# Sixty-four expert blocks in four weight buffers: another order of the blocks, and weight loads by row numbers on POOL

### What is the reference?

```python
gate_logits = x @ gate_w + gate_b
topk_vals, topk_idx = jax.lax.top_k(gate_logits, K)      # K = 2 of E = 16
topk_w = jax.nn.softmax(topk_vals, axis=-1)
h = jax.nn.relu(jnp.einsum('bsh,ehf->bsef', x, w1) + b1)
expert_out = jnp.einsum('bsef,efh->bseh', h, w2) + b2
sel = jnp.take_along_axis(expert_out, topk_idx[:, :, :, None], axis=2)
moe = jnp.sum(topk_w[..., None] * sel, axis=2)
```

### What was edited?

The blocks are permuted: the block taken as number b is now the sorted block `column(b)`, so buffer s goes through the sorted blocks 16 s to 16 s + 15 one after another. SyncE's loads are gone. POOL loads each block's weights by an indirect DMA of 128 rows of 8208 bytes, by a table of row numbers that VectorE makes; where the block has the same expert as the one before in the same buffer, the row numbers lie beyond the bound, and the rows are left out. The load of a block waits for the second matmuls of the block four before, not for VectorE's reading of them. Gathers run two blocks ahead, stores five blocks behind, and the 32 count columns beside the blocks come after them.

```diff
-LAG = 6
+LAG = 5
...
-BESIDE_C = 2
...
+        def column(b):
+
+            return b % BS * (MB // BS) + b // BS
...
-            with sp.Fori(0, MB // BS) as i:
-                for s in range(BS):
-                    after(sp, f"block_y{s}", i + 1)
-                    b = i * BS + s
-                    e = sp.value_load(block_e[0:1, bass.ds(b, 1)], min_val=0, max_val=E0 - 1)
-                    sp.dma_start(wexp[:, s, :], a["L0_experts"][bass.ds(e, 1), :, :].rearrange("a p f -> (a p) f")).then_inc(S(f"expert_in{s}"), 16)
...
+            expert_rows = a["L0_experts"].rearrange("e p f -> (e p) f")
+
             def gather_block(b):
                 if b >= BS:
                     pool.wait_ge(S("slots_tr"), b - BS + 1)
-                g.indirect_dma_start(xblk(b % BS), None, Xd, bass.IndirectOffsetOnAxis(ap=token_of[:, b:b + 1], axis=0)).then_inc(S(f"block_in{b % BS}"), 16)
+                c = column(b)
+                g.indirect_dma_start(xblk(b % BS), None, Xd, bass.IndirectOffsetOnAxis(ap=token_of[:, c:c + 1], axis=0)).then_inc(S(f"block_in{b % BS}"), 16)
+
+            def load_weights(b):
+                if b >= BS:
+                    pool.wait_ge(S("slots_yp"), b - BS + 1)
+                c = column(b)
+                g.indirect_dma_start(wexp[:, b % BS, :], None, expert_rows, bass.IndirectOffsetOnAxis(ap=weight_row[:, c:c + 1], axis=0),
+                                     bounds_check=E0 * P - 1, oob_is_err=False).then_inc(S(f"expert_in{b % BS}"), 16)
 
             pool.wait_ge(S("tokens_out"), 16 * 2 * NB)
             pool.wait_ge(S("slot_tables"), 1)
-            for b in range(MB + LAG):
+            for b in range(BS):
+                gather_block(b)
+                load_weights(b)
+            gather_block(BS)
+            gather_block(BS + 1)
+            for b in range(BS, MB + LAG):
                 if b < MB:
-                    gather_block(b)
+                    load_weights(b)
+                if b + 2 < MB:
+                    gather_block(b + 2)
                 if b >= LAG:
                     r = b - LAG
+                    c = column(r)
                     pool.wait_ge(S(f"block_y{r % BS}"), r // BS + 2)
-                    g.indirect_dma_start(Yd, bass.IndirectOffsetOnAxis(ap=result_of[:, r:r + 1], axis=0), yblk(r % BS), None).then_inc(S(f"block_stored{r % BS}"), 16)
-                    if r % 2:
-                        cell_column(Ac, cnt, "cells_c", EARLY_C * WC + r // 2)
-            for j in range((EARLY_C + BESIDE_C) * WC, CH):
+                    g.indirect_dma_start(Yd, bass.IndirectOffsetOnAxis(ap=result_of[:, c:c + 1], axis=0), yblk(r % BS), None).then_inc(S(f"block_stored{r % BS}"), 16)
+            for j in range(EARLY_C * WC, CH):
...
+            blk, again = (all_cs(9)[:, k * MB:(k + 1) * MB] for k in range(2))
...
+            V.tensor_copy(block_e[:, :], blk)
+            link(V.tensor_tensor(again[:, 1:MB], blk[:, 1:MB], blk[:, 0:MB - 1], ALU.is_equal))
+            link(V.memset(again.rearrange("p (s i) -> p s i", s=BS)[:, :, 0:1], 0.0))
+            link(V.scalar_tensor_tensor(out=again, in0=again, scalar=float(4 * E0), in1=blk, op0=ALU.mult, op1=ALU.add))
+            link(V.tensor_scalar(again, again, float(P), -float(2 * N + 1), ALU.mult, ALU.add))
+            link(V.tensor_scalar(weight_row[:, :], again, no_token[:, 0:1], None, ALU.add))
...
-                bias = block_bias(s)
+                bias = block_bias(s * (MB // BS))
...
-                    bias = block_bias(i * BS + s)
+                    bias = block_bias(i + s * (MB // BS))
```

More of the change, by code:

```diff
@@ L167, in program @@
         result_of = sb("result_of", [P, MB], I32)
+        weight_row = sb("weight_row", [P, MB], I32)
         tok_id = sb("tok_id", [TP, NT])
@@ L1393, in _ @@
             et = lambda k: cs[k].rearrange("p (e t) -> p e t", e=E0)
+            all_cs = lambda k: scratch(400 * k, 1, 400)
+            all_et = lambda k: all_cs(k).rearrange("p (e t) -> p e t", e=E0)
             expert = iota_j[0:TP, 0:E0].unsqueeze(2).broadcast_to([TP, E0, NT])
@@ L1397, in _ @@
             link(ins)
-            V.memset(cs[3], 1.0)
+            V.memset(all_cs(3), 1.0)
             link(V.tensor_tensor(cs[2], cs[0], cs[1], ALU.add))
             dve.sem_inc(S("choices"), 1)
-            link(V.memset(et(3)[:, :, 0:1], 0.0))
+            link(V.memset(all_et(3)[:, :, 0:1], 0.0))
             dve.wait_ge(S("gate_exp"), 1)
@@ L1406, in _ @@
             dve.wait_ge(S("ranks"), 1)
-            link(V.tensor_copy(cs[4], bank(1)[0:TP, 0:400]))
-            link(V.tensor_tensor_scan(cs[5], cs[3], cs[4], 0.0, ALU.mult, ALU.add))
+            link(V.tensor_copy(all_cs(4), bank(1)[:, 0:400]))
+            link(V.tensor_tensor_scan(all_cs(5), all_cs(3), all_cs(4), 0.0, ALU.mult, ALU.add))
             link(V.tensor_tensor(cs[6], cs[5], cs[4], ALU.subtract))
-            sm = lambda k: small[0:TP, k, :]
+            sm = lambda k: small[:, k, :]
             mx5_t = lambda k: scratch(4300 + k * NT, 1, NT, TP)
@@ L1414, in _ @@
             smi = small.bitcast(I32)
[L1415 to L1419, removed]
+            link(V.tensor_scalar(sm(0), all_et(5)[:, :, NT - 1], 127.0, None, ALU.add))
+            link(V.tensor_copy(smi[:, 1, :], sm(0)))
+            link(V.tensor_scalar(smi[:, 2, :], smi[:, 1, :], 7, None, ALU.arith_shift_right))
+            link(V.tensor_copy(sm(3), smi[:, 2, :]))
+            link(V.tensor_tensor_scan(sm(4), ones[:, 0:E0], sm(3), 0.0, ALU.mult, ALU.add))
             link(V.tensor_tensor(sm(5), sm(4), sm(3), ALU.subtract))
@@ L1422, in _ @@
             link(V.tensor_tensor(cs[7], cs[6], bank(0)[0:TP, 0:400], ALU.add))
-            link(V.tensor_tensor(et(7), et(7), sm(6).unsqueeze(2).broadcast_to([TP, E0, NT]), ALU.add))
+            link(V.tensor_tensor(et(7), et(7), sm(6)[0:TP, :].unsqueeze(2).broadcast_to([TP, E0, NT]), ALU.add))
             for j in range(2):
@@ L1438, in _ @@
                 dve.wait_ge(S("placed"), j + 1)
[L1439 to L1442, removed]
+            ends = scratch(0, 1, MB * (E0 - 1)).rearrange("p (b e) -> p b e", b=MB)
+            blk, again = (all_cs(9)[:, k * MB:(k + 1) * MB] for k in range(2))
+            link(V.tensor_tensor(ends, iota_j[:, 0:MB].unsqueeze(2).broadcast_to([P, MB, E0 - 1]),
+                                 sm(4)[:, 0:E0 - 1].unsqueeze(1).broadcast_to([P, MB, E0 - 1]), ALU.is_ge))
             link(V.tensor_reduce(blk, ends, AX.X, ALU.add))
-            link(V.tensor_copy(block_e[0:TP, :], blk))
+            V.tensor_copy(block_e[:, :], blk)
[4 more added lines that the diff above has]
+            link(V.tensor_scalar(weight_row[:, :], again, no_token[:, 0:1], None, ALU.add))
             dve.wait_ge(S("slot_tokens"), 1)
```

### What does the profiler show before the change?

One profiled execution on the slowest core, in us unless ns is written; L12 is line 12 of the kernel. 1 busy time (PEld: TensorE's weight loads), 2 busy tenths in 40 slices (PEclk: granted clock), 3 DMA queues, 4 the chain that ended last, 5 costly groups with the idle time before them and its releaser, 6 DMA issues.

```text
span 3105.6 us, 32303 instructions
## 1 busy us (share of the span) xinstructions
PE 2581.9 (83%) x12390; PEld 2184.3 (70%) x12390; DVE 1100.5 (35%) x2568; ACT 426.8 (14%) x751; POOL 1479.2 (48%) x1003
## 2 busy tenths in 40 slices
PE   0058876998997999999994889589999978888698
PEld 0058865877775888888883878578888867776476
DVE  3088874323223220001115000234445354544432
ACT  0000011111111000000000333210001311112222
POOL 2367777777777777777776565673000000000000
PEclk9996767999998999999996999899999989999799
DMA  9966654444433676666664898844434323322000
GB/s 362 351 205 206 171 171 80 81 58 87 75 52 40 130 188 150 147 152 154 154 133 102 276 299 289 227 70 112 112 104 124 114 84 89 96 84 69 31 17 25
DMA packets 238697, 424.92 MB, mean 137 GB/s; under 512 B 136897, under 2 KB 156234, under 8 KB 222666
## 3 DMA queue, kind: packets, MB, share of 16 engines
q1 hardware_dynamic: 108874, 364.30, 37.8%
q0 software_dynamic: 129696, 58.87, 14.4%
HBM read 366.03 MB, written 97.03 MB: 149 GB/s over the span
## 4 chain that ended last, share of the span: by engine, by line
PE 52%; POOL 16%; DVE 12%; DMA 8%; issue 6%; another core or an unknown queue 3%; ACT 2%; SPq 1%; DVEq 0%; POOLq 0%; ACTq 0%
PE PS L918 24%; POOL weight_cells L499 16%; PE PS L1011 7%; DMA big<-in_L_experts 4%; PE PS L728 4%; PE PS L740 3%; PE PS L1087 3%; DMA weight_cells<-wts,addr 2%; PE PS L971 2%; PE PS L979 2%; PE PS L887 2%; PE PS L748 1%; PE PS L721 1%; DVE hid L1257 1%
## 5 line engine op out<-in xcount | busy, mean ns | idle before, releaser
L918 PE MATMUL PS<-big,hid 125*125 125x256 f32 x3750 | 826.6, 381 | 0.5 <-ACT big L669 0.5
L499 POOL DMA_INDIRECT weight_cells<-wts,addr x416 | 667.9, 1605 | 302.4 <-issue 144.2
L918 PEld LDWEIGHTS PS<-big,hid 125*125 125x125 f32 x3750 | 705.6, 189 | 110.6 <-ACT big L669 1.3
L499 POOL DMA_INDIRECT count_cells<-cnt,addr x416 | 667.2, 1604 | 210.8 <-issue 138.6
L849 PE MATMUL PS<-hid,big 128*128 128x32 f32 x832 | 142.4, 343 | 187.8 <-DMA cols<-in_L_cols 103.7
L887 PE MATMUL PS<-big,hid 125*125 125x256 f32 x1250 | 282.3, 386 | 2.8 <-DMA hid<-weight_cells 2.4
L849 PEld LDWEIGHTS PS<-hid,big 128*128 128x128 f32 x832 | 142.6, 269 | 190.8 <-DMA cols<-in_L_cols 103.8
L887 PEld LDWEIGHTS PS<-big,hid 125*125 125x125 f32 x1250 | 238.1, 192 | 39.6 <-issue 2.6
L971 PE MATMUL PS<-hid,big 128*128 128x128 f32 x1024 | 134.7, 287 | 31.9 <-DMA big<-in_L_experts 31.8
L971 PEld LDWEIGHTS PS<-hid,big 128*128 128x128 f32 x1024 | 126.5, 201 | 38.5 <-issue 38.3
L1011 PE MATMUL PS<-big,hid 125*125 125x257 f32 x630 | 146.5, 386 | 0.3 <-DVE big L1520 0.2
(11 more groups left out here) (274 smaller groups left out, 2911.0 us busy)
## 6 DMA issues: line engine op xcount, KB each, us to landing
big<-in_L_experts SPq DMA_DIRECT2D x64, 1026.0 KB, 7.8
hid<-weight_cells SPq DMA_DIRECT2D x100, 500.0 KB, 3.6
weight_cells<-big POOLq DMA_DIRECT2D x25, 1562.5 KB, 38.6
count_cells<-zero_strip SPq DMA_DIRECT2D x25, 1562.5 KB, 8.4
hid<-weight_cells SPq DMA_DIRECT2D x125, 312.5 KB, 2.9
hid<-weight_cells SPq DMA_DIRECT2D x50, 562.5 KB, 3.8
big<-keys SPq DMA_DIRECT2D x26, 1024.0 KB, 4.8
hid<-count_cells SPq DMA_DIRECT2D x50, 500.0 KB, 3.5
```

Of the source, the lines that this page charges most:

```text
L499: g.indirect_dma_start(to, bass.IndirectOffsetOnAxis(ap=addr[:, j:j + 1], axis=0), value[:, j:j + 1], None, compute_op=ALU.add).then_inc(S ...
L918: ins = T.matmul(bank(HB0 + q % HBN)[0:TP, 0:D], ring(k % RING, CHW)[0:TP, (d - lo) * TP:(d - lo + 1) * TP], HOP_IN[h][:, d, 0:D], start=( ...
```

### How fast was the old version?

| what | before |
|---|---|
| median of three runs | 3103.06 us |
| profiled execution: time / span | 3107.37 / 3105.6 us |
| PE busy | 2581.9 us (83%) |
| POOL busy | 1479.2 us (48%) |
| weight loads `big<-in_L_experts` x64 | 1026.0 KB each, 7.8 us from issue to landing (median) |
| stores `expert_results<-hid,result_of` x64 on POOL (L522) | 61.8 us, mean 965 ns |
| count columns `count_cells<-cnt,addr` x416 on POOL (L499) | 667.2 us, mean 1604 ns |
| share of the chain that ended last, L971 / DMA of expert weights | 2% / 4% |

### What was predicted before the run?

POOL was to bound the blocks at 250 us, partly hiding expert changes of 28 us at most: 266 us, 22 us less. With 2 us lost early and regained at the last stores, the kernel takes 3081 us, range 3050 to 3116.

### What happened to the run time?

New time over old: 0.9916, so faster.

The kernel after took 3074.14 us (median of six runs, 3067.32 to 3085.67), the kernel before 3101.64 us (six runs, 3096.17 to 3111.91): ratio 0.9916, 95% interval 0.9891 to 0.9941, a gain of some 27 us.

A forecast was written before the change was run, and what follows sets the result against it.

The forecast's parts named there:

- That the gain lies in the weights' traffic: Expert blocks: 49 us above TensorE's 239 us are weight waits (31.8 us in 28), lesser waits and matmuls at lower clock.
- How many loads stay real: Expert blocks: of 64 weight loads about 17 to 20 stay real, four at the start and some 14 changes of expert.
- That left-out loads don't stop TensorE: Expert blocks: a left-out load only runs through the queue; a gather takes about 6.5 us, a buffer leaves about 7.4 us.
- POOL as the new limit, 3.9 us per block: Expert blocks: gather, store and load at about 1.0 us and 0.3 us each, 3.9 us per block, 250 us in all.
- What the changes of expert cost: Expert blocks: real changes land 8 to 10 us after release, cost about 2 us each, 14 make 28 us at most.
- Start and end: VectorE instructions and a slower first load cost 2 us; a less filled queue gives as much back at the last stores.
- The count columns: After the blocks: 32 columns cost POOL about 65 us more, done near 2170 us, last group wanted only from 2342 us.
- The time: Whole kernel: 3081 us, range 3050 to 3116; faster by over 0.2% 0.70, within 0.2% 0.09, slower 0.21.
- The rival in which a load by row numbers costs POOL 2 us or more: Expert blocks: 4.9 us or more each, stage 314 us, kernel 3129 us; chance of slower by over 0.2% 0.21.

### Why was the prediction right on the time, and where it missed?

**The main cause.** The kernel gained 27 us (0.9916, interval 0.9891 to 0.9941), and some 20 of them because 45 of 64 weight loads of 1 MB no longer move. With all loads made real again and everything else as after the change, the kernel took 3094.7 us instead of 3074.1, and the expert blocks 276.6 us instead of 251.7. With all loads of the kernel before but the first four shrunk to 2 KB and nothing else changed, the blocks took 240.6 us instead of 288.0, TensorE's own time, and the kernel 3055.4 us. So the bytes held up all 47 us of the blocks, 1 MB for every 3.7 us of matmuls, with the DMA engines busy 0.86 of the stretch. The change gets 36 of the 47, as it has a price of its own: three DMAs per block on POOL, and 19 loads that stay real. The other 6 to 7 us of the kernel's gain are there with all loads real (3094.7 us), and there too with nothing but the 32 count columns moved out of the blocks (3094.6 us).

**That the gain lies in the weights' traffic: right.** The waits on weights went from 31.8 us in 28 to 9.1 us in 9, and TensorE's busy time fell by 13.6 us more. The granted clock (0.96, then 0.99) can't be all of these: with all loads real the clock was 0.99 too, and the busy time 251.7 us against 242.6 after the change.

**How many loads stay real: right.** It was put at 17 to 20, four at the start and some 14 changes; the bytes say 45 left out and 19 real, four at the start and 15 changes.

**That left-out loads don't stop TensorE: right, with the landing sized too long.** The prediction let such a load take as long as a gather, 6.5 us, against 7.4 us that a buffer leaves. It lands in 2.1 us, and the buffer leaves 7.5 us.

**POOL as the new limit, 3.9 us per block: right.** The period in the trace is 3.91 us. With 32 columns of counts put back on POOL beside the blocks, TensorE waited 47.1 us for weights at a DMA share of 0.39, the blocks took 306.8 us and the kernel 3126 us, slower than before the change. With only the first four loads real, TensorE kept its 3.73 us per block for about thirty blocks and then took POOL's 3.91; the blocks took 246.2 us.

**What the changes of expert cost: mis-sized.** The prediction took about 2 us for each of 14 changes, 28 us at most, hid a part of them behind POOL's 250 us, and put the blocks at 266 us, 14 us too long. Measured, the 15 changes cost 9.1 us of waits, 0.6 us each: nine made TensorE wait, for 0.2 to 2.1 us, and six didn't. The real loads behind the start add 5.5 us to the blocks (251.7 against 246.2 without them). The landing wasn't the miss: it was put at 8 to 10 us after the release of the slot, and the nine loads landed 7.7 to 10.0 us after it, 6.0 to 8.3 us after POOL's start. The miss lies in adding the two costs, where one feeds on the other. The lateness that POOL has gathered by then covers 7.5 of the 9.1 us of waits, as in the load that came 1.6 us late and stopped TensorE for 1.24 us; while TensorE stops, POOL catches up. So the blocks together take POOL's pace, 64 times 3.91 us or 250 us, and 1.5 us more, where the prediction had 16 us more.

**Start and end: not shown, and missed.** The tables and the first load were to cost 2 us, and the first matmul of the blocks starts at 1702.5 instead of 1700.5 us. But this start lies between 1696.1 and 1713.4 us in the profiled executions of the kernels here, and after the change POOL went from a count column to the first gather with 0.30 us between them, so it didn't wait for the tables. The 2 us can't be put down to them. As much was to come back at the last stores, and nothing did: TensorE waits 28.62 us behind the blocks before and 28.74 us after.

**The count columns: right.** POOL finishes them at 2157.2 us (2170 was predicted, with blocks 14 us longer), and TensorE takes up the last group at 2309 us, without a wait for it in the chain.

**The time.** 3081 us was predicted and 3074.1 measured, a gain of 22 us against 27.5. That it came so near is in part luck. The blocks were to gain 22 us, and they gained 36.3 in the two profiled executions, whose spans differ by 34.1 us; the medians differ by 27.5 us only, since runs of one kernel lie up to 18 us apart and the profiled one of the kernel before was 5.7 us above its median. The rival in which a load by row numbers costs POOL 2 us or more fell at 1.02 us per load. Its outcome is real by another road: with the columns put back a block costs 4.90 us of POOL, and the kernel took 3126 us, where that rival had 4.9 us and 3129. The change avoided this by moving them.

**What stays open.** The profiled blocks are 6.9 us shorter with the columns moved alone (281.1 against 288.0), and that kernel took 3094.6 us (0.9977, interval 0.9959 to 0.9995). But the same kernel with the earlier release, at 279.2 us of blocks, took 3102.1 us on another chip (1.0004, interval 0.9989 to 1.0019). So whether the moved columns are worth 6 us of the whole or none isn't settled. The clock may share in the difference: the matmuls of the stretch took 256.1 us at 0.96 before and 252.5 us at 0.98 with the columns moved. Nor was the new order of the blocks run with SyncE leaving loads out, which would spare POOL its third DMA per block.

**What a landing takes, and who issues.** The page "DMA: Bandwidth & Descriptors" of the Trainium skill, in "Anatomy of one DMA — SWDGE (gpsimd) path", gives a DMA from POOL a fixed 2.0 us, mostly completion. The trace agrees: left-out loads land in 2.1 us (median) although nothing moves, and this is why TensorE didn't wait for one while POOL was at most 3.3 us behind. By the formula in the same section of the Trainium skill 1 MB would take 4.4 us, an estimate from that page; the loads took 8.3 us (median) when all were real, and 6.0 us at the least after the change, so it doesn't hold for a load beside gathers and stores, and the measurement decides. The same page of the Trainium skill, in "Issuing engines are not separate DMA queues", says that DMAs issued by ScalarE, SyncE or POOL run on the same 16 DMA engines. The traces fit this: with all bytes moving and the same early release, the blocks took 276.6 us with POOL issuing the loads and 279.2 us with SyncE.

### What carries over to other kernels?

Where a stretch is bound by bytes that it loads again and again, order the work so that a buffer keeps its data, and leave the load out by an index beyond the bound; asking for the bytes 0.8 us earlier gave 2 us of the blocks and nothing of the whole here, with the DMA engines busy 0.82 to 0.88 of the time. Count the instructions of the engine that issues: a left-out load costs POOL as much as a real one (1.02 us and 0.3 us to the next), and at three per block of 3.73 us POOL is the new limit, so its other work must go elsewhere first. Two costs that share a slack don't add up: here the blocks took 251.7 us, near the pace of the slower engine alone (250 us), and not the 266 us of a sum.

### What was not expected of the hardware?

- A DMA by row numbers whose 128 rows all lie beyond the bound still takes POOL 1.02 us (median of 64, of which 60 left out) and lands after 2.1 us.
- Weight loads asked for 0.8 us earlier landed 8.4 us after their issue instead of 7.5 (medians), and the stretch kept its length within 2 us.
- The other DMAs gain with the bytes gone: token gathers landed after 7.2 us (median) with all loads real and 3.1 us after the change, stores of results after 6.4 and 2.7 us.
